# Static plan remade with costs read from a trace, and no identity products between the stages

## The edit

The costs of the stages are replaced, the scheduler's model of hand-over and clock is replaced, and the priority tables are replaced by larger ones, so that every engine's order and the banks differ. `KEEP_BUSY` has new entries (186 products), which the plan counts, but the kernel issues none of them: `extra` is always empty. The products of WARM_UP stay. No stage's own instructions change.

```diff
 COSTS = {
-    "stats": (("vector", 0.45), ("pool", 0.85)), "norm": (("vector", 0.35),), "bias": (("pool", 1.3),),
+    "stats": (("vector", 0.56), ("pool", 0.86)), "norm": (("vector", 0.33),), "bias": (("pool", 1.27),),
-    "blocks 0": (("vector", 1.1),), "blocks 1": (("scalar", 1.65),),
+    "blocks 0": (("vector", 0.53),), "blocks 1": (("scalar", 0.8),),
-    "select": (("vector", 1.15),), "shift": (("pool", 2.1),),
+    "select": (("vector", 1.02),), "select out": (("vector", 1.535),), "shift": (("pool", 2.05),),
-    "probs": (("tensor", 0.45), ("scalar", 0.5)), "values": (("tensor", 0.46),), "o4": (("scalar", 0.5),),
+    "probs": (("tensor", 0.44), ("scalar", 0.48)), "values": (("tensor", 0.3),), "o4": (("scalar", 0.48),),
...
+SEEN_AFTER = {"tensor": 0.21, "scalar": 0.145, "vector": 0.12, "pool": 0.05, "sync": 0.05, "DMA": 0.05}
+SEES_AFTER = {"tensor": 0.04, "pool": 0.05}
 HAND_OVER = 0.2
+STRETCH, SWITCH = 1.08, 0.095
-PAUSE, COLD = 2.0, 3.4
...
-AHEAD = {"self0": (60.3, 58.3), "cross0": (20.7, 0.7), "mlp0": (-20, -40), "cross1": (140, 58.6),
...
+AHEAD = {("bias", "self0", 0): -1286.5, ("bias", "self0", 1): -540.9, ("blocks", "self0", 0): 35.8,
...
-            first[part] += AHEAD_OF_ALL.get(what, 0)
-            if what in LANE_STAGES:
-                first[part] += AHEAD.get(name, (0, 0))[k[0]]
-            else:
-                first[part] += AHEAD_BY_STAGE.get(what, {}).get(k[0] if what == "mods" else name, 0)
+            first[part] += AHEAD.get((what, name, *k[:1]), 0)
+            first[part] += AHEAD_ALONE.get((what, name, *k), 0)
...
             if engine == "tensor":
-                if at - free_at[engine] > PAUSE:
-                    cold_until = at + COLD
-                end += min(self.cost(*part), max(0.0, (cold_until - at) / 2))
+                what, si, *k = part[0]
+                extra = EXTRA * KEEP_BUSY.get((what, SITES[si]["name"], *k), 0)
+                end = at + STRETCH * (self.cost(*part) + extra)
...
-                extra = [KEEP_BUSY[what, name, *k]] if (what, name, *k) in KEEP_BUSY else []
+                extra = []
```

More of the change, by code:

```diff
@@ L225 @@
-    "v": (("tensor", 1.75), ("vector", 0.65)),
-    "blocks 0": (("vector", 1.1),), "blocks 1": (("scalar", 1.65),),
-    "raw": (("tensor", 0.9),), "scores": (("vector", 1.25),), "scores topk": (("scalar", 0.5),),
-    "scores win": (("vector", 0.62),), "exp win": (("scalar", 1.05),),
-    "select": (("vector", 1.15),), "shift": (("pool", 2.1),),
-    "exp": (("scalar", 0.6),), "exp topk": (("scalar", 1.2), ("pool", 1.25)),
-    "probs": (("tensor", 0.45), ("scalar", 0.5)), "values": (("tensor", 0.46),), "o4": (("scalar", 0.5),),
@@ L232 @@
[L232 to L238, removed]
@@ L239 @@
-    "up swiglu": (("tensor", 1.35), ("scalar", 0.45), ("vector", 1.2)),
-    "up gelu": (("tensor", 1.35), ("scalar", 0.9), ("vector", 1.3)),
-    "weights": (("scalar", 1.0), ("pool", 2.35)),
-    "load": (("sync", 2.5), ("DMA", 10)), "load mods": (("sync", 1.5), ("DMA", 6)),
-    "mods": (("tensor", 0.9), ("vector", 0.35)),
-    "mod columns": (("tensor", 0.25), ("scalar", 0.2), ("pool", 0.4)), "gate": (("tensor", 0.45), ("scalar", 0.28)),
-    "selectors": (("pool", 4.5),), "gather": (("tensor", 0.47), ("scalar", 0.6)),
@@ new lines @@
+    "bias gated": (("pool", 2.07),),
+    "turn in": (("tensor", 0.44), ("scalar", 0.9)), "turn in plain": (("tensor", 0.44), ("scalar", 0.55)),
+    "turn in mlp": (("tensor", 0.44), ("scalar", 1.81), ("vector", 0.6)),
+    "q": (("tensor", 1.73), ("scalar", 0.73)), "q full": (("tensor", 1.73), ("scalar", 0.73), ("vector", 0.79)),
+    "k": (("tensor", 1.73), ("scalar", 0.73)), "k full": (("tensor", 1.73), ("scalar", 0.73), ("vector", 0.79)),
+    "v": (("tensor", 1.73), ("vector", 0.6)),
+    "blocks 0": (("vector", 0.53),), "blocks 1": (("scalar", 0.8),),
@@ new lines @@
+    "raw": (("tensor", 1.0),), "scores": (("vector", 1.32),), "scores topk": (("scalar", 0.48),),
+    "scores win": (("vector", 0.6),), "exp win": (("scalar", 1.0),),
+    "select": (("vector", 1.02),), "select out": (("vector", 1.535),), "shift": (("pool", 2.05),),
+    "exp": (("scalar", 0.53),), "exp topk": (("scalar", 1.03), ("pool", 1.27)),
+    "probs": (("tensor", 0.44), ("scalar", 0.48)), "values": (("tensor", 0.3),), "o4": (("scalar", 0.48),),
+    "split": (("tensor", 0.44), ("vector", 0.62)), "output": (("tensor", 0.22), ("scalar", 0.27)),
@@ new lines @@
+    "out": (("tensor", 0.87), ("vector", 0.36)), "gate weights": (("pool", 1.27),),
+    "down": (("tensor", 0.7),), "out mlp": (("tensor", 0.7), ("vector", 0.79)),
+    "context stats": (("vector", 0.57), ("pool", 0.86)), "context norm": (("vector", 0.33),),
+    "context turn": (("tensor", 0.22), ("scalar", 0.33)),
+    "context keys": (("tensor", 0.86), ("scalar", 0.4), ("vector", 0.38)),
+    "context values": (("tensor", 0.86), ("vector", 0.52)),
+    "up swiglu": (("tensor", 1.41), ("scalar", 0.36), ("vector", 1.18)),
@@ new lines @@
+    "up gelu": (("tensor", 1.41), ("scalar", 0.72), ("vector", 1.33)),
+    "weights": (("scalar", 0.95), ("pool", 2.35)),
+    "load": (("sync", 2.5), ("DMA", 10)), "load mods": (("sync", 1.5), ("DMA", 6)),
+    "mods": (("tensor", 0.9), ("vector", 0.33)),
+    "mod columns": (("tensor", 0.22), ("scalar", 0.07), ("pool", 0.3)), "gate": (("tensor", 0.43), ("scalar", 0.27)),
+    "selectors": (("pool", 4.9),), "gather": (("tensor", 0.47), ("scalar", 0.48)),
+    "raw maxima": (("tensor", 0.33),), "maxima": (("vector", 0.6),),
@@ L251 @@
+    "maxima rows": (("vector", 0.28), ("tensor", 0.11), ("scalar", 0.17), ("sync", 1.3), ("DMA", 1.9)),
+    "raw core": (("tensor", 0.23),), "core scores": (("scalar", 0.485),), "core values": (("tensor", 0.455),),
+    "core o4": (("scalar", 0.28),), "core split": (("tensor", 0.22), ("vector", 0.44)),
+    "back": (("tensor", 0.44), ("scalar", 0.49)),
 }
@@ L256, in cut @@
     return tuple((engine, round(0.5 * us + 0.1, 2)) for engine, us in cost)
+SEEN_AFTER = {"tensor": 0.21, "scalar": 0.145, "vector": 0.12, "pool": 0.05, "sync": 0.05, "DMA": 0.05}
+SEES_AFTER = {"tensor": 0.04, "pool": 0.05}
 HAND_OVER = 0.2
+STRETCH, SWITCH = 1.08, 0.095
+TILING = {"raw": "4 rows", "raw maxima": "2 rows", "raw core": "2 rows", "values": "columns",
+          "core values": "columns", "mods": "columns"}
 TABLES = {"exp": "exp", "exp win": "exp", "exp topk": "exp", "core scores": "exp", "up swiglu": "silu", "up gelu": "gelu"}
 TABLE_LOAD = 1.3
-PAUSE, COLD = 2.0, 3.4
 ARRIVAL = {"x0": 4.3, "x1": 8.5, "self0": 11, "early": 20, "context": 20, "cross0": 26, "mlp0": 38,
@@ L313 @@
-EXTRA = 0.22
+AHEAD = {("bias", "self0", 0): -1286.5, ("bias", "self0", 1): -540.9, ("blocks", "self0", 0): 35.8,
[5 rows of a table added]
+         ("load mods", "self0", "late"): -375.5, ("load x", "self0", 0): -0.4,
+         ("mod columns", "self0", "early"): -1240.7, ("mod columns", "self0", "late"): -4689.2,
+         ("mods", "self0", "early"): -867, ("mods", "self0", "late"): -15.5, ("norm", "self0", 0): -59.7,
[8 rows of a table added]
+         ("context keys", "cross0"): 135.6, ("context turn", "cross0"): -2575.8, ("context values", "cross0"): -33,
+         ("exp", "cross0", 0): 30.8, ("exp", "cross0", 1): 1008.8, ("gate weights", "cross0"): 12.7,
[16 rows of a table added]
+         ("context keys", "cross1"): -44.1, ("context norm", "cross1"): -332.7, ("context stats", "cross1"): -183.7,
+         ("context turn", "cross1"): 619.9, ("context values", "cross1"): 61.6, ("exp", "cross1", 1): -44.1,
[10 rows of a table added]
+         ("core scores", "self2", 0): -552.3, ("core scores", "self2", 1): 25.2, ("core split", "self2", 0): 114.6,
+         ("core split", "self2", 1): 213.9, ("core values", "self2", 0): -62.5, ("core values", "self2", 1): -1936.1,
+         ("gate weights", "self2"): -275.1, ("gather", "self2", 0): -1371.5, ("gather", "self2", 1): 99.6,
+         ("k", "self2", 0): 65.2, ("k", "self2", 1): 198.2, ("load", "self2"): -233.3, ("maxima", "self2", 0): 271.3,
+         ("maxima", "self2", 1): 1197.1, ("maxima rows", "self2", 0): 2460.2, ("maxima rows", "self2", 1): 1549.7,
+         ("norm", "self2", 0): 940.9, ("norm", "self2", 1): 243.9, ("out", "self2", 0): -3.3,
+         ("out", "self2", 1): 492.9, ("q", "self2", 0): -436.4, ("q", "self2", 1): -737.7,
+         ("raw core", "self2", 0): 2196.4, ("raw core", "self2", 1): 1051, ("raw maxima", "self2", 0): 2120.1,
+         ("raw maxima", "self2", 1): 99.8, ("selectors", "self2"): 67.4, ("stats", "self2", 0): -3.3,
+         ("stats", "self2", 1): -29.6, ("turn in", "self2", 0): -1.3, ("turn in", "self2", 1): 41.2,
+         ("v", "self2", 0): -211.6, ("v", "self2", 1): -1027.7, ("bias", "cross2", 0): -575.5,
+         ("bias", "cross2", 1): 31.8, ("context keys", "cross2"): 5.7, ("context norm", "cross2"): -512.8,
+         ("context stats", "cross2"): -90.5, ("context turn", "cross2"): -103.2, ("context values", "cross2"): 156.6,
[15 rows of a table added]
```

(49 more changed lines are left out.)

113 lines of the change are left out of this document (added), and 266 rows, old and new, of tables (AHEAD, AHEAD_ALONE, KEEP_BUSY).

## The program it belongs to

```python
# layer 0: windowed self attention, top-16 cross attention, SwiGLU
h = _self_attn(_ln(x) * (1 + sc_msa) + sh_msa, w_qkv, b_qkv, w_so, b_so); x = x + h * g_msa
scores = einsum('bqhd,bkhd->bhqk', q, k) / sqrt(D)
top_s, top_i = jax.lax.top_k(scores, TOPK)          # 16 largest of each row
attn = softmax(top_s); o = einsum('bhqk,bhqkd->bqhd', attn, vg)
x = x + (o @ w_co + b_co) * g_mca
x = x + (silu(a) * b @ w_m2 + b_m2) * g_mlp
# layer 1: cross attention          x = x_q + (softmax(q k / sqrt(dh)) v @ Wp + bp)
# layer 2: full self attention, cross attention, GELU MLP
# layer 3: full self attention, cross attention, GELU MLP
```

## Baseline

| what | value |
|---|---|
| time, median of 3 runs | 444.15 us (443.4 to 445.63) |
| the profiled execution: its span on the slowest core, core 3 | 445.3 us |
| spans of the eight cores in it | 431.3 to 445.3 us |
| TensorE matmul (PE) busy | 393.6 us, 88% |
| TensorE weight load (PEld) busy | 306.6 us, 69% |
| VectorE (DVE) busy | 280.8 us, 63% |
| ScalarE (ACT) busy | 240.3 us, 54% |
| GpSimd (POOL) busy | 137.9 us, 31% |
| mean granted TensorE clock: core 0, core 3 | 0.960, 0.892 |

### Its profile

One profiled execution on the slowest core, in us unless ns is written; L12 is line 12 of the kernel. 1 busy time (PEld: TensorE's weight loads), 2 busy tenths in 40 slices (PEclk: granted clock), 3 DMA queues, 4 the chain that ended last, 5 costly groups with the idle time before them and its releaser, 6 DMA issues. The chain is left out here.

```text
span 445.3 us, 8922 instructions; the slowest of 8 cores (431.3 to 445.3 us)
## 1 busy us (share of the span) xinstructions
PE 393.6 (88%) x3153; PEld 306.6 (69%) x3153; DVE 280.8 (63%) x929; ACT 240.3 (54%) x524; POOL 137.9 (31%) x186
## 2 busy tenths in 40 slices
PE   8999999167799998979899999988899997989776
PEld 8875867156489997768765555577699874438566
DVE  3325458999658577585388996275696459613454
ACT  1669865434474121775554777844661575572551
POOL 6105265555864005475300000102321353002030
PEclk9888888655888888998998999999999997899999
DMA  7996604000003002300400000003040600000000
GB/s 195 262 338 205 254 2 119 1 1 2 0 1 119 0 2 68 133 2 0 119 1 3 3 4 2 2 1 119 2 121 0 202 2 1 2 3 1 0 1 24
DMA packets 8879, 25.83 MB, mean 58 GB/s; under 512 B 930, under 2 KB 4484, under 8 KB 7556
## 3 DMA queue, kind: packets, MB, share of 16 engines
q1 hardware_dynamic: 8836, 25.27, 18.0%
HBM read 24.90 MB, written 0.26 MB: 57 GB/s over the span
## 5 line engine op out<-in xcount | busy, mean ns | idle before, releaser
L1020 POOL TENSOR_SCALAR rstd<-mv 128x1 f32<-128x1 f32 x36 | 8.6, 238 | 202.0 <-DVE mv L1348 200.3
L1505 DVE TENSOR_REDUCE nm<-pad 128x1 f32<-128x512 f32 x96 | 59.7, 683 | 11.6 <-PE pad L1854 11.5
L1253 ACT ACTIVATE pr<-pad 128x512 f32<-128x512 f32 x96 | 50.8, 601 | 18.9 <-PE pad L1876 18.8
L1545 PE MATMUL pad<-ident 128*128 128x128 f32 x262 | 45.3, 316 | 3.9 <-POOL ident L955 1.6
L1683 PE MATMUL pad<-ident,pr 128*128 128x128 f32 x176 | 30.5, 311 | 16.8 <-POOL pr L1077 12.9
L1545 PEld LDWEIGHTS pad<-ident 128*128 128x128 f32 x262 | 39.4, 223 | 8.5 <-ACT O L1196 2.0
L1083 POOL TENSOR_TENSOR wL<-wM,wH 128x1024 fp32r<-128x1024 f32 x14 | 33.2, 2370 | 29.5 <-ACT wH L1231 29.4
L1613 PE MATMUL pad<-hT,wA 128*128 128x256 f32 (+1 forms) x152 | 38.4, 405 | 3.0 <-ACT hT L1098 3.0
L1683 PEld LDWEIGHTS pad<-ident,pr 128*128 128x128 f32 x176 | 22.3, 157 | 24.2 <-ACT pr L1179 15.4
L1451 DVE TENSOR_REDUCE mx<-pad 128x8 f32<-128x512 f32 (+1 forms) x36 | 23.7, 684 | 23.1 <-PE pad L1672 16.0
L1613 PEld LDWEIGHTS pad<-hT,wA 128*128 128x128 f32 x152 | 29.5, 210 | 8.9 <-issue 2.9
(11 more groups left out here) (154 smaller groups left out, 916.4 us busy)
## 6 DMA issues: line engine op xcount, KB each, us to landing
mod_late<-in_modulations SPq DMA_DIRECT2D x4, 1024.0 KB, 13.1
wM<-in_L_xcond_w_m SPq DMA_DIRECT2D x1, 2048.0 KB, 16.0
wM<-in_L_xcond_W_mlp SPq DMA_DIRECT2D x2, 1024.0 KB, 6.0
wM<-in_L_xcond_fc_w SPq DMA_DIRECT2D x2, 1024.0 KB, 6.6
mod_early<-in_modulations SPq DMA_DIRECT2D x1, 1792.0 KB, 15.4
wM<-in_L_xcond_w_m SPq DMA_DIRECT2D x1, 1024.0 KB, 18.3
wA<-in_L_xcond_w_qkv SPq DMA_DIRECT2D x1, 768.0 KB, 7.8
wA<-in_L_xcond_W_qkv SPq DMA_DIRECT2D x1, 768.0 KB, 4.1
```

What stands on the lines that cost most here:

```text
L1253: act.activation(pr[:, pr_slot[who], :], whole(bank_of[who]), ACT.Exp, scale=SCALE) \
L1505: dve.tensor_reduce(nm[:, n % 2, r, m:m + 1], whole(bank_of[what, si, u, g, r, m]), AX.X, ALU.max, negate=True).then_inc(vector.sem, vecto ...
L1545: mm(whole(bank)[:, 0:P], ident[:, :], ident[:, :], start=True, stop=True)
```

## A guess before measuring

TensorE was taken to bound the kernel nearly everywhere, except VectorE in the top-16 selection. From 444 us, less 9 for removed products, less 10 for the order, plus 12 for the clock, it predicted 437 us, range 424 to 450.

## On the chip

Run time went down by 3.2%.

The kernel after takes 429.51 us (median of 4 runs, 428.42 to 434.43) against 444.62 us for the kernel before (median of 4). The ratio is 0.9682, with a 95% interval of 0.9615 to 0.9749: faster by 3.2%, or 15.1 us of medians. Some executions, in which a few cores are granted a lower clock, take some per cent longer, and the ratios leave them out.

The account below looks back on a forecast made before the run.

Parts of the forecast that it names:

- The order: Whole kernel: a plan with costs near the measured ones recovers a fifth of TensorE's 51.7 us idle time, 10 us.
- The removed products: Between the stages: about 37 us of identity products go; 9 us come back, 12 us are lost to a lower clock.
- The clock was said to fall where TensorE pauses: Granted clock falls at TensorE pauses, to 0.59 in the selection and 0.88 from 356 to 400 us.
- The selection: Top-16 selection: VectorE, busy for all of 33 us, sets an unchanged floor; a better order only puts other work under it.
- The way to a slower kernel: Removed products had kept the clock up between sites; later matmuls run at 0.88, costing some 28 us, not 12: 453 us.

## Afterwards

### Why the prediction was right in direction and too small in size

The main cause of the outcome is the new order of the work. With the old order and no products between the stages the kernel took 449.6 us, 1.7% more than before; with the new order and no products, 427.9 to 429.5 us, 3.2% less. So the order alone is worth 4.8% (0.968 over 1.0174), some 21 us. With the products issued in both it is worth 4.1 to 4.3%, some 18 us. Leaving the products out is no part of the gain, it takes some of it back. "Order" stands here for the whole plan: the PSUM banks of the stages changed with it, and no kernel changed one without the other.

- **The order, predicted at 10 us, was the step that failed: its size.** The prediction took TensorE's idle time of 51.7 us and let the plan recover a fifth. But that idle time, and the 57.2 us of core 0, counted the identity products as busy. Compared without products, on core 0 of each kernel, the old order leaves TensorE idle for 76.7 us (span 441.8, busy 365.1) and the new one for 61.9 us (span 422.6, busy 360.7). That is a fifth, 14.8 us, of a base half as large again. Another 4.4 us is busy time, with 100 us of the span at half speed in the old order and 72 us in the new one: the clock, counted only as a loss, was in part a gain of the order. The rest of the 21 us is in the slowest core of the eight, which the time is read from: over four executions it took 444.9 to 450.1 us with the old order without products and 426.4 to 432.4 us in the kernel after.
- **The removed products, predicted at 9 us back and 12 us lost through the clock, 3 us net.** The net had the right sign and was too small. Measured it was 1.7% in the old order, about 8 us, and 1.1% in the new one, 427.9 against 423.0 us, about 5 us. (A little more was removed than the 37 us of the prediction: of the 38 records in the first 30 us only 28 belong to the products that stay.) The two terms were not timed apart. On core 0, with 38.2 us of products left out of the old order, TensorE's busy time fell by only 9.0 us and its idle time rose by 19.5 us: the other matmuls were busy for some 29 us more, with 63 us more at half speed. The lower clock thus cost more TensorE time than the 12 us of its term, part of it where TensorE would have waited. The prediction spread the loss over all matmul work after 178 us. It lay in two places. The last two sites, where one lane runs alone, took 38.1 us with products and 42.8 without in the old order, 37.4 and 42.7 in the new one. The end of layer 1 came some 4 us later without products in either order. Full attention of layer 2 took 86.9 us with products and 85.9 without in the old order, at no loss.
- **The clock was said to fall where TensorE pauses.** That fits the selection (0.59, TensorE busy for 17.40 of 33 us) and only loosely the full attention of layer 3. There the kernel after was busy on TensorE for 8.70 of 10 us just before the clock fell, and for 10.00 of 10 us at half speed, and the new plan with its products fell too. Also, the rows of the kernel before were those of a core that was granted 0.81 for 136 us of its span, which no term of the sum took in.
- **The selection, where VectorE's work was said to be a floor and the gain to lie in work put under it, was right as far as it went.** VectorE is busy for 44.8 and 44.7 us of the same 47 us in both orders without products. TensorE issues 244 matmuls there instead of 190 and runs at 0.87 of its clock instead of 0.61. The longest wait, for the shifted scores, fell from 14.5 to 4.1 us in total on core 0. But this was not the whole of it. The selection itself ends no earlier, at 116.4 us with the new order and 112.7 us with the old one. At the start of layer 2 the kernel is ahead by 8.5 us, the full attention of layer 2 gives 7.8 us more, and the rest 1.0 us.
- **The way to a slower kernel, 28 us lost to the clock and 453 us in the end,** did not come. The clock did fall further, to 0.77 from 356 to 400 us, but the loss stayed at 5 to 8 us over the whole kernel.

That 429.5 us lies inside the range of 424 to 450 us is in part luck, as two errors of opposite sign partly cancel: the order gained 11 us more than its term, and the missing products took back 2 to 5 us more than theirs.

What of the order makes the 21 us is shown only by place. That it is the larger distance of the two lanes is read from the traces, 31.0 us against 14.9 at the end of the top-16 attention and 20.7 against 5.6 at the end of the MLP of layer 0, and was not isolated: no kernel changed the distance alone. In two kernels one half of the order was new, up to the end of layer 1 or behind it. As a whole they took 457.0 and 446.3 us, so neither half alone made the kernel faster than before. On the four cores of die 1, where the profiles show at most 4 us at 0.81 and none of the longest spell at half speed (51 us, on a core of die 0), they gained 5.0 and 3.8 us over the old order without products, and the full new order 18.7 us. Of the missing 9.9 us, some 8 us are the places where the two orders were joined, 3.4 and 4.8 us on the cores read.

The order does not come from the measured costs alone. With those costs and no priority tables the kernel took 473 to 485 us; with the tables and the old costs and model, 489 us.

### What to carry to other kernels

Before sizing what a better order can recover, take filler work such as the identity products out of the busy time: idle time that fillers hide is idle time. When two copies of the same chain share the engines, try other distances between them (31 us instead of 15 went with the gain here, though it was not tested alone), and judge an order by the ends of its stages on cores with equal clocks. Do not carry priority tables found by search over to other costs: here the same tables gave 489 us with the old costs and 428 us with their own.

### What the runs showed of the hardware

**The granted clock had a third level that came to some cores and not to others.** Beside 1.0 and 0.5 (2.4 and 1.2 GHz) the records hold stretches at 0.8125. In the kernel before, cores 2 and 3 had it for 133 and 136 us and cores 6 and 7 for 115 and 119 us, while cores 0, 1, 4 and 5 had none; in the new plan with products cores 0 and 1 had 157 us, the others none. In those two profiles the cores of such a pair had it alike and another pair of the same die had none. The products are not what brings it: a repeat of the new plan with products had none on any core, and the kernel without priority tables, which issues none, had 129 and 146 us on cores 0 and 1. The cores with it ended at 441.5 to 445.3 us in the kernel before, the others at 431.3 to 440.0. The Trainium skill, page "TensorE: Matmul & The Clock Gate", Part 1, tells of a peak-current limiter that takes a whole die to 13/16 of the clock once a third core of it runs dense matmuls. The level agrees with 0.8125. As to the die, the first profile of the kernel after agrees, where all four cores of die 0 had 30.3 us of it and those of die 1 3.3 to 3.5 us; the two kernels above do not: there it took two cores of four, and the measurement decides.

**TensorE can be granted half speed while it is nearly always busy.** Windows of self3, the full attention of layer 3, in the kernel after, core 0:

```profile
337.00:347.00 10.00, 8.70 (x47) 5.76 (x47) 9.97 (x18) 6.07 (x11) 7.11 (x3) 1.00 0.00 1
347.00:357.00 10.00, 9.21 (x54) 5.32 (x54) 8.78 (x19) 7.84 (x14) 2.35 (x1) 0.55 0.01 3
357.00:367.00 10.00, 10.00 (x71) 4.25 (x67) 3.25 (x8) 6.13 (x12) 0.02 (x1) 0.50 0.01 4
```

TensorE was busy for 8.70 of 10 us before the clock fell to 1.2 GHz and for 10.00 of 10 us while it stayed there. The new plan with its products fell there as well (0.62 in 345 to 355, then 0.50 in 355 to 365 us), with seven products in the 20 us from 335 to 355 us. So these did not hold the clock up, and here the busy share of the page alone does not tell the clock.

**Half speed can last five times as long on one core as on another in the same work.** In the kernel with the new order up to the end of layer 1 and the old one behind, cores 3 and 4 both fell to half speed in self2, the full attention of layer 2, at 223.2 and 223.7 us, each busy for 9.5 of the 10 us before. Core 3, then core 4, at half speed, and core 4 after it:

```profile
223.20:274.40 51.20, 49.00 (x291) 22.50 (x295) 32.62 (x70) 24.45 (x50) 0.00 (x0) 0.50 0.01 2
```

```profile
223.70:233.90 10.20, 8.13 (x53) 4.34 (x55) 8.25 (x21) 4.49 (x9) 0.00 (x0) 0.50 0.01 2
233.90:260.00 26.10, 24.46 (x249) 11.94 (x251) 23.48 (x50) 19.59 (x42) 0.00 (x0) 1.00 0.01 3
```

Core 4 was back at full speed after 10.2 us, core 3 after 51.2 us, and core 3 ended self2 15.1 us later. Why the one came back and the other did not was not found.
